# Selective scan in 16 states: ninth gathered block placed before the state's own scan, y copied in state 1, and y x silu(z) on VectorE

### What is the reference?

```python
xin, z = split(x @ in_proj)                  # 384 channels each
u = silu(depthwise_conv3x3(xin))
dt, B, C = split(u @ x_proj)
delta = softplus(dt @ dt_proj + dt_bias)     # A = -exp(A_log)
for t in tokens:                             # 2304
    h = exp(delta[t] * A) * h + delta[t] * u[t] * B[t]     # h: 384 x 16
    y[t] = sum over the 16 states of h * C[t]
y = layernorm(y + u * D) * ln_g + ln_b
out = (y * silu(z)) @ out_proj @ fuse        # then instance norm, + x
```

### Which lines change?

In TensorE's gather, the wait for the next state's decay of tile 2 becomes a wait for the decay of the same state; in the chunk behind the last, where no state is scanned, it waits for the last near scan. VectorE's near scan waits for the ninth block of state s-2 instead of s-3. ScalarE copies y in state 1 instead of 2 (for the last chunk still in 2). The product y x silu(z) leaves GpSimd and is done by VectorE in state 14, between the far and the near scan; GpSimd waits for it in state 15.

```diff
@@ TensorE: gather_up
                 if on("S", m):
-                    if k + 1 < ST:
-                        pe.wait_ge(decayed.sem, decayed.after(m, f"{k + 1}.2"))
-                    elif on("A", m):
-                        pe.wait_ge(decayed.sem, decayed.after(m, "0.2"))
-                    else:
-                        pe.wait_ge(scanned.sem, scanned.after(m, f"{k}.2"))
+                    pe.wait_ge(decayed.sem, decayed.after(m if k >= AHEAD else m.shift(-1), f"{k}.2"))
+                else:
+                    pe.wait_ge(scanned.sem, scanned.after(m.shift(-1), f"{ST - 1}.2"))
                 block(src, 8, s).then_inc(nine.sem, 1)
@@ ScalarE: take_y
                 if i == 2 and on("S", n):
-                    act.wait_ge(scanned.sem, scanned.after(n, "2.2"))
+                    act.wait_ge(scanned.sem, scanned.after(n, "1.2"))
@@ ScalarE: emit
-                    if O and s == 2:
+                    if O and s == (1 if n.off < NS else 2):
                         take_y(n, 0), take_y(n, 1), take_y(n, 2)
@@ GpSimd
-            def gate(n):
-
-                pool.wait_ge(affined.sem, affined.after(n, f"{ND - 1}"))
-                pool.wait_ge(sz_set.sem, sz_set.after(n, "sz"))
-                nc.gpsimd.tensor_tensor(og[:], og[:], sz[:], ALU.mult).then_inc(gated.sem, 1)
-
@@ GpSimd: emit
-                    if O and s == 14 and n.off < NS:
-                        gate(n)
+                    if O and s == 15 and n.off < NS:
+                        pool.wait_ge(gated.sem, gated.after(n, "x"))
@@ VectorE: scan_near
-                if s >= 3:
-                    dve.wait_ge(nine.sem, nine.after(n, f"{s - 3}"))
+                if s >= 2:
+                    dve.wait_ge(nine.sem, nine.after(n, f"{s - 2}"))
                 elif n.off:
-                    dve.wait_ge(nine.sem, nine.after(n if s else n.shift(-1), f"{ST - 3 + s}"))
+                    dve.wait_ge(nine.sem, nine.after(n, f"{ST - 2 + s}"))
@@ VectorE: emit
+                    if O and s == 14 and n.off < NS:
+                        dve.wait_ge(affined.sem, affined.after(n, f"{ND - 1}"))
+                        dve.wait_ge(sz_set.sem, sz_set.after(n, "sz"))
+                        nc.vector.tensor_tensor(og[:], og[:], sz[:], ALU.mult).then_inc(gated.sem, 1)
                     if S:
                         scan_near(n, s)
                         scale(n, s)
```

### What did one profiled run look like?

The page is one execution under the profiler, slowest core; times in us unless marked ns, Lnnn a source line. Parts: engine busy times, 40 slices in busy tenths (PEclk is TensorE's granted clock), DMA queues, the critical chain, the costliest instruction groups (busy, mean ns, idle before and its releaser), DMA issues. The chain is left out here.

```text
span 749.3 us, 10418 instructions; the slowest of 8 cores (745.5 to 749.3 us)
## 1 busy us (share of the span) xinstructions
PE 629.2 (84%) x3651; PEld 506.5 (68%) x3651; DVE 514.8 (69%) x747; ACT 389.5 (52%) x801; POOL 408.3 (54%) x286
## 2 busy tenths in 40 slices
PE   9987778768876887789667465978999999999998
PEld 6654465447544655566455454658999999999997
DVE  6788777788888888877978989558543343343444
ACT  2746654776477657755775575455441241231243
POOL 3399687859885988588869987348400000000000
PEclk9999889899989998889886779898999999999999
DMA  7346464445654474557556662030000000000000
GB/s 173 56 135 115 73 91 91 90 59 86 101 78 75 80 102 88 72 75 99 82 141 133 140 122 35 1 94 3 1 1 13 13 1 14 13 5 8 13 1 25
DMA packets 38691, 48.64 MB, mean 65 GB/s; under 512 B 7152, under 2 KB 37872, under 8 KB 38384
## 3 DMA queue, kind: packets, MB, share of 16 engines
q1 hardware_dynamic: 35520, 44.36, 33.6%
q10 hardware_dynamic: 3120, 3.62, 1.6%
HBM read 45.90 MB, written 2.06 MB: 64 GB/s over the span
## 5 line engine op out<-in xcount | busy, mean ns | idle before, releaser
L919 POOL TENSOR_TENSOR drive<-du,brow 128x1152 f32<-128x1152 f32 x95 | 251.4, 2647 | 9.3 <-DMA brow<-rows_dram 9.3
L503 PE MATMUL gather<-ident,prod 128*128 128x128 f32 x864 | 128.3, 301 | 97.2 <-DVE prod L1010 66.9
L503 PEld LDWEIGHTS gather<-ident,prod 128*128 128x128 f32 x864 | 108.6, 156 | 129.3 <-issue 102.0
L717 ACT ACTIVATE far<-delta,aneg 128x384 f32<-128x384 f32 x192 | 104.3, 575 | 144.3 <-DVE hst L1019 144.2
L1019 DVE TENSOR_TENSOR_SCAN hst<-far,drive 128x770 f32<-128x770 f32 x96 | 168.4, 1754 | 7.1 <-ACT far L717 7.0
L894 POOL TENSOR_TENSOR prod<-hst,crow 128x384 f32<-128x384 f32 x96 | 89.6, 933 | 83.4 <-DVE hst L1029 46.7
L1010 DVE TENSOR_TENSOR prod<-hst,cps 128x768 f32<-128x768 f32 x96 | 90.4, 942 | 61.4 <-issue 42.7
L1335 POOL TENSOR_SCALAR trs<-tmv 96x3 f32<-96x3 f32 x16 | 6.1, 381 | 194.3 <-DVE tmv L1700 193.9
L1029 DVE TENSOR_TENSOR_SCAN hst<-gather,carry,drive 128x384 f32<-128x384 f32 x80 | 79.6, 995 | 2.2 <-ACT far L717 1.9
L420 PE MATMUL fill<-xin_high,weights 128*128 128x398 f32 x180 | 64.3, 497 | 0.0
L498 PE MATMUL cps<-low,pick_r 128*128 128x384 f32 x96 | 59.4, 619 | 0.0
(11 more groups left out here) (245 smaller groups left out, 1291.6 us busy)
## 6 DMA issues: line engine op xcount, KB each, us to landing
brow<-rows_dram SPq DMA_DIRECT2D x96, 192.0 KB, 4.5
crow<-crows_dram SPq DMA_DIRECT2D x96, 192.0 KB, 4.5
out_dram<-x_a SPq DMA_DIRECT2D x8, 144.0 KB, 1.8
weights<-wmm_dram ACTq DMA_DIRECT2D x1, 1024.0 KB, 8.2
weights<-wkt_dram ACTq DMA_DIRECT2D x1, 1024.0 KB, 8.0
x_a<-x_dram SPq DMA_DIRECT2D x1, 936.0 KB, 8.2
out_dram<-x_b SPq DMA_DIRECT2D x8, 72.0 KB, 2.0
weights<-wmt_dram ACTq DMA_DIRECT2D x1, 512.0 KB, 7.6
```

The lines of the kernel that those rows point to most:

```text
L503: return nc.tensor.matmul(gather_flat[:, bass.ts(b, P)], src[:, b % ND, bass.ts(b // ND, P)], ident[:], is_transpose=True, start=(s == 0 a ...
L717: nc.scalar.activation(decay[m], delta[:, par, m, :], ACT.Exp, scale=aneg[:, m, s:s + 1]).then_inc(decayed.sem, 1)
L919: nc.gpsimd.tensor_tensor(drive[:, t % RING, :, 1:], du[:], brow[:, t % RING, :].unsqueeze(1).broadcast_to([P, ND, TC]), ALU.mult).then_in ...
```

### What were the times without the change?

| | |
|---|---|
| time, median of 3 (range) | 751.54 us (750.4 to 752.17) |
| profiled execution | 751.09 us, span of the slowest core 749.3 us |
| spans of the 8 cores | 745.5 to 749.3 us, granted clock 0.922 to 0.929 |
| busy: TensorE, VectorE, ScalarE, GpSimd | 629.2, 514.8, 389.5, 408.3 us |
| the scans of the 6 chunks | 36.2 to about 470 us of the span |
| VectorE far scan L1019, x96 | mean 1754 ns |
| VectorE near scan L1029, with carry, x80 | mean 995 ns |
| GpSimd drive L919, x95; product L894, x96 | mean 2647 and 933 ns |
| GpSimd y x silu(z) L875, x5 | median 2651 ns |
| ScalarE decay L717, x288 | means 569 to 575 ns |

### Faster or slower?

Change in run time: +3.6%.

| | before | after |
|---|---|---|
| time, median | 751.27 us (750.4 to 752.17) | 778.6 us (773.93 to 783.3) |
| ratio, 95% interval | | 1.0364 [1.0278, 1.045] |
| span of the slowest core, profiled | 749.3 us | 772.5 us |
| busy: TensorE, VectorE, ScalarE, GpSimd | 629.2, 514.8, 389.5, 408.3 us | 641.8, 527.0, 392.3, 395.0 us |

A forecast was written before the change was run, and what follows sets the result against it. No engine was full; engines' waits for each other set each 72.6 us chunk. A gain of 7 us less 1.36 for the product left some 5.6 a chunk, 28 over five: 751.5 - 28 = 723.5, taken as 724, between 707 and 742.

The forecast's parts named there:

- A gain of 28 us: Selective scan, whole kernel: some 5.6 us a chunk over five chunks, rest of the program untouched.
- The step that the product's waits would go: VectorE before the product: waits of 1 to 1.6 us should mostly go, returning up to about 11 us a chunk.
- TensorE's late gather: TensorE in one state: gather waited 1.86 us, took 1.18 us, with 2.84 us of convolution behind it, delaying C's broadcast.
- The gather's wait of 1.86 us: TensorE before the gather: waiting for the next state's decay; some 1.9 us of idle time was to go.
- The step that this gives 7 us a chunk: Selective scan: 7 us a chunk counted from up to about 11, allowing for TensorE nearly full, fresher GpSimd product, ScalarE waits.
- the waits for ScalarE: Selective scan: waits for ScalarE stay, one reason for counting 7 us a chunk instead of up to about 11.
- The step that convolution would be the limit: TensorE in the states with convolution: becomes nearly full once its idle time before the gather goes.
- the way to a slower kernel: Near scan waits for a younger state's ninth block, behind convolution and GpSimd's product: near 760 us; chance of slower 0.06.
- The block's queue: TensorE: the ninth block of a state one younger queues behind 2.8 us of convolution and GpSimd's product.
- 1 us in half of 96 states: VectorE's near scan: loss beyond what it gains if the ninth block comes late, ending near 760 us.
- The step that the product with silu(z) costs 1.36 us a chunk: VectorE taking over the product: about 1.36 us a chunk, like its sum of the same shape, off the 7 us.

### Why was the prediction wrong?

A gain of 28 us was forecast (724 us, range 707 to 742), and the kernel took 778.6 us, 27 us more than before.

**Main cause.** The near scan of state s now waits for the ninth block of state s-2, and TensorE works in a fixed order in which that block stands behind work that waits for ScalarE: the projection of u, which needs silu(u), the step-size and z projections and the transposes back, which need emptied banks. VectorE's wait for this block grew from 0.2 to 78.0 us, of which 55.8 stand before the near scans of states 6, 10 and 11. With the change's new waits alone and the product left on GpSimd the kernel took 771.8 us, 21 us over before. With the changed kernel's projection of u put behind the gather it took 763.1 us, 15.5 us less; with the step-size, z and input projections and the transposes back of states 8 to 12 also issued one state later, 732.4 us, which is 46 us under the changed kernel and 18 us under the one before. Order of issue was all that was changed. Part of these waits is TensorE's lower granted clock: in the step from state 5 to 6 some 7 of the 18.7 us lost, by the rows in the last section.

**The step that the product's waits would go: right.** TensorE's late gather was said to hold up the broadcast of C and with it VectorE's product. TensorE's waits before the gather fell from 97.2 to 0.9 us, the idle time before the product from 61.4 us to 0.0, and the states with plain convolution became shorter together (115.6 us for states 0 to 4 over all chunks, 126.5 before). The gather's wait of 1.86 us, which the prediction puts down to the next state's decay, bears the name of VectorE's product in its row; the code makes it wait for the decay, which ended 0.15 us before the gather began:

```profile
248.77 0.56 ACT L717 ACTIVATE gather<-delta,aneg 128x384 f32<-128x384 f32 x1
...
249.48 1.18 PE L503 MATMUL gather<-ident,prod 128*128 128x128 f32 x9 [1.86 <-DVE prod L1010]
```

**The step that this gives 7 us a chunk: wrong, the one that decided.** It counted what was removed and took the waits for ScalarE to stay as they were. But an old wait of TensorE for ScalarE had cost VectorE little, since the near scan needed a block issued a state earlier and had that state as slack. The change spent this slack on the product's side and made the same ScalarE waits count in full on the near scan's side. One look at what TensorE has between two gathers in states 5, 9 and 10, and at what each item waits for, would have shown it: near scan 6 waited 3.93 us behind a projection that had itself waited 2.50 us.

**The step that convolution would be the limit: wrong.** TensorE was expected to be short of time in the convolution states and the way to a slower kernel was seen there, with 760 us. There the convolution pieces cost little: in one chunk the near scans of states 1 to 4 were 3.83 us apart, where states without a wait took 3.45, and the loss lay in other states. The block's queue was named, but not the members of it that wait. Nor does the figure follow from its terms: 1 us in half of 96 states is 48 us, which less the 28 us counted as gain gives 771.5 us and not 760.

**The step that the product with silu(z) costs 1.36 us a chunk: the instruction was mis-sized.** It took a median of 3.13 us of VectorE's time, since in four of the five chunks it began beside GpSimd's drive and ended after that, in one chunk 1.2 us after. Moving it alone cost 11 us in all (761.6 us against 750.7); the same with the drive held back until the product was done took 754.1 us, the product then 1.33 us. So about 7.5 of its 11 us were this overlap, which the plan of the kernel avoids for VectorE's other products of this size by making GpSimd wait for them. In the changed kernel, where VectorE waited anyway, the product cost less: with it put back on GpSimd the kernel took 771.8 us against 778.6, and these 6.8 us are what 1.36 us in each of five chunks comes to, by luck and not by the reason given.

**Was the shorter lag a bad idea?** No. In the order that suits it, the kernel with the shorter lag and the moved product took 732.4 us; the same order with the old waits and the product on GpSimd took 805.4 us. With the waiting work moved as well, the change gained 18 us of the 28 forecast.

### What carries over to other kernels?

When a wait is moved to an earlier event, list what the waited-for instruction stands behind in its engine's order, and what each of those items itself waits for. Slack removed at one place is paid wherever it was hiding another engine's lateness. Put items that wait for a third engine behind the one on the critical path, and let them come only when their inputs are ready; and judge such an order only together with the waits that it was made for, as here the two halves cost 55 and 27 us alone and gained 18 us together.

### What did the runs show of the hardware?

A VectorE product of two tensors in SBUF and a GpSimd product did not run side by side. With the drive running from 343.56 to 346.26, the product that began at 344.32 ended at 347.47, 3.15 us in all; without a drive beside it, it took 1.33 us. The Trainium skill, page "SBUF — State Buffer", section "SBUF: two separate sides", states that VectorE and GpSimd share a port pair, an exclusive lock which whoever starts first holds for the whole instruction, and that a VectorE operation with two SBUF inputs needs it against a GpSimd operation that reads SBUF. The trace agrees: the product ended 1.21 us after the drive, about its own length.

TensorE ran part of the stretches ahead of the late near scans at its lower clock. The projection of u, over the whole run, in the kernel before and in that after (ns min/median/max):

```profile
L442 PE MATMUL fill<-u,xpw x36: 486/486/537, 21.6 to 366.1; 128*64 128x384 f32 x36
```

```profile
L442 PE MATMUL fill<-u,xpw x36: 486/844/873, 21.6 to 384.4; 128*64 128x384 f32 x36
```

The length of the wait ahead of it does not decide this. In the kernel after, the projection of chunk 2 and that of chunk 3 both came after 2.50 us:

```profile
217.43 2.12 PE L442 MATMUL fill<-u,xpw 128*64 128x384 f32 x6 [2.50 <-ACT u L680]
```

```profile
298.57 4.07 PE L442 MATMUL fill<-u,xpw 128*64 128x384 f32 x6 [2.50 <-ACT u L680]
```

The stretches from near scan 5 to 6 in these two chunks, and from 9 to 11 in the second, all in the kernel after (length; busy us of TensorE, its weight loads, VectorE, ScalarE, GpSimd; then the granted clock, DMA share, GB/s):

```profile
212.59:219.92 7.33, 4.12 (x15) 1.75 (x14) 5.44 (x12) 7.15 (x11) 4.52 (x3) 1.00 0.47 115
293.74:303.16 9.42, 6.21 (x14) 2.36 (x13) 5.43 (x12) 8.16 (x12) 4.51 (x3) 0.72 0.46 103
315.23:329.89 14.66, 9.45 (x28) 5.50 (x27) 7.04 (x8) 8.64 (x18) 7.69 (x5) 0.62 0.57 81
```

Granted clocks of 0.72 and 0.62 lie between the levels of 1.2 and 2.4 GHz, so part of these stretches ran at the lower one. In the kernel before, the step from 5 to 6 took 5.41 us at 1.00, and states 9 to 11 had 0.82. So in chunk 3 the queue alone cost 1.92 us of this step (5.41 to 7.33) and the clock 2.09 more (7.33 to 9.42). The five chunks took 9.41, 8.19, 7.33, 9.42 and 9.42 us, at clocks of 0.72, 0.87, 1.00, 0.72 and 0.68; an estimate from these is that some 7 of the 18.7 us lost in this step are the clock's. With the projection behind the gather the clock was 1.00 in all five. What makes the clock fall in one chunk and not in another stays open, and for the steps from 9 to 11 its share was not separated.
